# A third layer normalisation joined to the projections behind it, and slot logits multiplied quarter by quarter

## The chip, the cores and the metric

The kernel runs on one core of one Trainium2 chip. The metric is the device time of one launch in microseconds. Three runs of the kernel before gave 786.36, 783.07 and 786.14 us, a median of 786.14 us.

## The reference

The kernel computes a two-layer tower on 2048 tokens with 192 features, in float32:

```
h = embed(tokens)
h = h + softmax_attention(layernorm(h))        # 12 heads, causal
h = h + soft_mixture(layernorm(h))             # 8 experts x 4 slots
h = h + linear_attention(layernorm(h))         # 4 heads of 64, a running state
h = h + routed_experts(layernorm(h))           # 8 experts, 2 per token

soft_mixture(x): xn = x / |x|;  sp = slots / |slots| * scale;  logits = xn @ sp   # 32 slots
                 D = softmax over tokens;  C = softmax over slots
                 out = C @ (gelu(D.T @ xn @ W_down + b_down) @ W_up + b_up)
linear_attention(x): q = elu(x Wq)+1;  k = elu(x Wk)+1;  v = x Wv
                 S += k v^T;  z += k;  out = (q S / q z) @ Wo * sigmoid(x Wg)
```

## The kernel before, in words

The program is a row of blocks. Each block holds one instruction stream per engine, and a barrier of all engines stands between two blocks. Inside a block only semaphores order the engines. The tokens are 16 tiles of 128 rows (NT), in four quarters of 512 columns (NQ, QW). `h` and the normalised rows `xn` have tokens on the partitions; `xT` and `xl` hold the same rows turned, as a high part and the remainder (a split product of five matmuls takes their place for one exact one). The blocks that matter here, in order:

1. **Output of softmax attention** (`softmax_out`, L1178 to L1260). It adds to `h` and gathers the statistics of each tile.
2. **Second normalisation** (`layernorm`, L260 to L362, with `l2=True` and `slots`). VectorE first blanks and squares the slot weights (L1308 to L1311), finishes the statistics, waits for ScalarE's root (L327), makes the reciprocal (L296), and divides the slot weights in seven small instructions (L1320 to L1334) while ScalarE takes a second root. Then it normalises 14 tiles (L314); GpSimd does the last two (L282). ScalarE doubles the last 64 columns of each pair of tiles (L340), TensorE turns the pair into one PSUM bank (L357, L358), ScalarE copies it as the high part (L347), and VectorE subtracts that to get the low part (L319, L320). The count of the pairs done is `lows_made`. TensorE runs filler matmuls (`keep_busy`, L170) where it has nothing else to do: 22 at the start, 16 at the end. A tiny Sqrt on a spare column (L325) comes first on ScalarE and loads its function table.
3. **Slot mixture** (`slot_mixture`, L1337 to L1540). TensorE multiplies the logits of all quarters into one bank, 20 matmuls (L1487). ScalarE copies them (L1447). Then follows a chain of small steps over VectorE (L1395 to L1432), ScalarE and TensorE, with `d_maxes` (L1397), `d_sums` (L1407), `d_share` (L1416) and `d_shares` (L1422) among them, then 16 additions to `h` with statistics, and 16 fillers on TensorE. GpSimd meanwhile splits the weights of the next block's projections into high and low parts (L227, L229).
4. **Third normalisation** (`layernorm` again, without slots), ending with 16 fillers.
5. **Linear projections** (`linear_project`, L1543 to L1617). 16 units (k and q, two head pairs, four quarters) of five matmuls of 512 columns (L244) go through eight banks. ScalarE maps each with Exp and Relu (L1607, L1608), VectorE joins the two (L1597). After the units, the keys are turned back in 16 pairs of transposes (L1584), which ScalarE keeps (L1613), and 16 groups of five matmuls of 448 columns (L252) make values and gate, which ScalarE copies and maps with Sigmoid (L1615, L1616). All turns stand before all groups of rows.
6. **Linear attention**, the router and the experts, which the change leaves alone.

## Time and profile before

| | |
|---|---|
| median of three runs | 786.14 us |
| the profiled execution, its own time | 785.48 us |
| its span, first to last instruction | 783.6 us |
| mean granted clock of TensorE | 0.949 of 2.4 GHz |
| TensorE busy with matmuls | 703.0 us, 90% |
| VectorE busy | 539.3 us, 69% |
| ScalarE busy | 434.0 us, 55% |
| GpSimd busy | 95.9 us, 12% |

The span is what the profiler saw from the first to the last instruction, and the execution's own time has another 1.9 us around it. The busy shares are means over stages that differ. The blocks that the change touches lie between 425 and 523.8 us of the span, an eighth of it. PE stands for TensorE's matmuls, PEld for its weight loads, DVE for VectorE, ACT for ScalarE, POOL for GpSimd, SP for the queue that issues most DMAs. A row in order of time has the start, the length, and in brackets how long the engine had been idle before it and what released it. The starts of matmuls are the safer number, as their ends overlap.

### The profile page before, as it was taken

What the parts mean: (1) busy time and instruction counts of PE and PEld (TensorE: products, weight loads), DVE (VectorE), ACT (ScalarE), POOL (GpSimd) and SP (SyncE); (2) the same over time, 40 slices, a digit from 0 to 9 for tenths busy, and PEclk for the clock granted to TensorE, in tenths of its full rate; (3) what the DMA queues carried; (4) which work ended last, traced back from release to release, by engine and by line L of the source; (5) the groups of instructions that cost most, each with busy time, mean ns of one, the idle gap of its engine ahead of it and who ended that gap; (6) DMA issues with size and microseconds to landing.
All of it is one profiled execution on the core that took longest, in us unless ns stands there. A gap on an engine that the chain in (4) does not pass through costs nothing. (4 is left out here: it accounts for less than half of the span.)

```text
span 783.6 us, 13722 instructions
## 1 busy us (share of the span) xinstructions
PE 703.0 (90%) x5094; PEld 471.5 (60%) x5102; DVE 539.3 (69%) x1253; ACT 434.0 (55%) x908; POOL 95.9 (12%) x81
## 2 busy tenths in 40 slices
PE   5799788898999999999998878999989999999992
PEld 5476433343344343443366445889965899999992
DVE  5875989797999899985039667416667866666650
ACT  1555234555767777778963416952235745555540
POOL 3000000000000000000000301000000025555553
PEclk9999679598999999999999979999999999999996
DMA  7000000000000000000011000000013035665534
GB/s 189 0 2 8 2 2 2 0 3 3 2 1 3 1 3 1 2 2 3 1 24 35 18 0 11 1 1 2 2 35 117 30 94 106 119 123 102 106 41 101
DMA packets 29284, 25.41 MB, mean 32 GB/s; under 512 B 7480, under 2 KB 26942, under 8 KB 29118
## 3 DMA queue, kind: packets, MB, share of 16 engines
q1 hardware_dynamic: 19956, 18.20, 8.4%
q0 software_dynamic: 6912, 4.72, 5.5%
q10 hardware_dynamic: 2352, 1.63, 0.8%
q8 instruction: 42, 0.69, 0.4%
q14 instruction: 22, 0.18, 0.1%
HBM read 18.05 MB, written 7.86 MB: 33 GB/s over the span
## 5 line engine op out<-in xcount | busy, mean ns | idle before, releaser
L1133 DVE TENSOR_REDUCE pmax<-PS 128x1 f32<-128x512 f32 (+3 forms) x432 | 252.4, 651 | 30.1 <-PE PS L1059 17.9
L1172 ACT ACTIVATE probs<-PS 128x512 f32<-128x512 f32 x408 | 212.4, 611 | 95.9 <-PE PS L1093 64.2
L1119 PE MATMUL PS<-probs,v 128*32 128x512 f32 (+1 forms) x960 | 114.8, 560 | 1.5 <-ACT o L1175 1.4
L1059 PE MATMUL PS<-ks,qs 48*128 48x512 f32 (+2 forms) x480 | 104.3, 465 | 12.5 <-DVE pmax L1133 8.9
L1093 PE MATMUL PS<-qs,ks 50*128 50x512 f32 (+1 forms) x480 | 97.3, 443 | 10.7 <-DMA qs<-mT 5.7
L1059 PEld LDWEIGHTS PS<-ks,qs 48*128 48x128 f32 x480 | 47.1, 200 | 93.8 <-DVE pmax L1133 54.3
L2219 POOL DMA_INDIRECT row_sums<-expert_out,slot_index x48 | 75.6, 1575 | 113.8 <-DVE expert_out L2303 90.0
L1093 PEld LDWEIGHTS PS<-qs,ks 50*128 50x128 f32 x480 | 47.6, 198 | 49.4 <-ACT probs L1172 18.3
L2242 PE MATMUL PS<-moe_xin,wi_high 128*128 128x320 f32 x288 | 72.5, 316 | 1.4 <-PEq L1865 1.4
L2259 PE MATMUL PS<-wo_parts,hid_high 128*128 128x384 f32 x240 | 69.7, 360 | 1.1 <-DVE hid_low L2310 1.1
L2310 DVE SCALAR_TENSOR_TENSOR hid_low<-PS,hid_high 128x320 fp32r<-128x320 f32 x96 | 46.5, 490 | 22.9 <-ACT hid_high L2399 22.4
L2260 PE MATMUL PS<-wo_parts,hid_low 128*128 128x192 f32 x240 | 60.2, 251 | 0.0
L2242 PE MATMUL PS<-moe_xin,wi_low 128*128 128x320 f32 x192 | 58.5, 312 | 0.0
L282 POOL TENSOR_SCALAR xn<-h,mv,rstd 128x192 f32<-128x192 f32 x4 | 4.8, 1196 | 427.7 <-DVE rstd L311 403.4
L2399 ACT ACTIVATE hid_high<-PS 128x320 fp32r<-128x320 f32 x96 | 41.0, 436 | 23.5 <-PE PS L2242 22.6
L2242 PEld LDWEIGHTS PS<-moe_xin,wi_high 128*128 128x128 f32 x288 | 50.6, 192 | 1.7 <-issue 1.7
L1035 PE MATMUL PS<-masks 64*128 64x128 bf16 (+1 forms) x528 | 48.3, 258 | 0.0
L2259 PEld LDWEIGHTS PS<-wo_parts,hid_high 128*128 128x128 f32 x240 | 45.1, 188 | 1.4 <-DVE hid_low L2310 1.3
L2260 PEld LDWEIGHTS PS<-wo_parts,hid_low 128*128 128x128 f32 x240 | 45.8, 191 | 0.0
L2409 ACT ACTIVATE expert_out<-PS,slot_gates 128x192 f32<-128x192 f32 x40 | 16.8, 420 | 48.2 <-PE PS L2260 48.2
L1119 PEld LDWEIGHTS PS<-probs,v 128*32 128x32 f32 x960 | 20.0, 110 | 31.6 <-issue 18.1
L2242 PEld LDWEIGHTS PS<-moe_xin,wi_low 128*128 128x128 f32 x192 | 36.8, 192 | 0.0
(299 smaller groups left out, 1067.1 us busy)
## 6 DMA issues: line engine op xcount, KB each, us to landing
wo<-in_L_ffn_wo SPq DMA_DIRECT2D x8, 576.0 KB, 4.7
wi<-in_L_ffn_wi SPq DMA_DIRECT2D x8, 384.0 KB, 3.4
wi<-in_L_ffn_wi SPq DMA_DIRECT2D x16, 192.0 KB, 4.2
xn<-in_pe ACTq DMA_DIRECT2D x4, 384.0 KB, 6.4
row_sums<-h SPq DMA_DIRECT2D x2, 768.0 KB, 9.3
out<-row_sums SPq DMA_DIRECT2D x2, 768.0 KB, 6.0
qs<-mT SPq DMA_DIRECT2D x48, 4.0 KB
row_sums<-expert_out,slot_index POOLq DMA_INDIRECT x48, 3.6
```

Source lines behind the costliest of these rows:

```text
L1035: mm = nc.tensor.matmul(out, att["masks"][rows, 0, half, :], moving, start=False, stop=half == 1, skip_group_check=True)
L1059: mm = nc.tensor.matmul(k.PS[:, banks[i], at * width:(at + 1) * width], qs[rows, 2 * g + pair, qt * P:(qt + 1) * P], ks[rows, 2 * g + pair ...
L1093: mm = nc.tensor.matmul(k.PS[:, banks[i], at:at + n], ks[rows, 2 * g + pair, kt * P:(kt + 1) * P], qs[rows, 2 * g + pair, c * QW + start:c ...
L1119: mm = nc.tensor.matmul(k.PS[HROW * j:HROW * (j + 1), B_PV, start:start + cols], v[:, kt, row:row + HROW], probs[n % PROBS][:, j, at:at + ...
L1133: nc.vector.tensor_reduce(row[:, heads, kc], k.PS[:, bank, 0:width * len(pairs)].rearrange("p (a n) -> p a n", n=width), AX.X, ALU.max).th ...
L1172: nc.scalar.activation(dst, src, ACT.Exp, scale=SCALE).then_inc(exped, 1)
L2219: nc.gpsimd.indirect_dma_start(moe["sums"][half], bass.IndirectOffsetOnAxis(index[:, e, at:at + 1], 0), eo[:, e % 2, s, :], None, compute_ ...
L2242: last = mm(k.PS[:, n % RING, 0:SH], w[:, e % 2, at, cols], xin[:, e, part, rows], start=i == 0, stop=i == len(pairs) - 1)
L2259: mm(out, hh[:, t, rows], wop[:, e % 2, t].rearrange("p k d -> p (k d)"), start=t == 0, stop=False, skip_group_check=True)
L2260: last = mm(out[:, 0:D], hl[:, t, rows], wop[:, e % 2, t, 0, :], start=False, stop=t == NF - 1, skip_group_check=True)
L2310: nc.vector.scalar_tensor_tensor(hl[:, t, s * SH:(s + 1) * SH], k.PS[:, n % RING, 0:SH], 0.0, f(hh[:, t, s * SH:(s + 1) * SH]), ALU.max, A ...
L2399: nc.scalar.activation(hh[:, t, s * SH:(s + 1) * SH], k.PS[:, n % RING, 0:SH], ACT.Relu).then_inc(hid_high, 1)
```

## The change

In the second normalisation the squares of the slot weights move behind the reciprocal and its two followers, and the divisions behind the 14 normalisations. The logits' matmuls move out of the mixture: each quarter is multiplied when its four tiles are turned and subtracted, with three fillers behind each of the first three quarters; 17 fillers instead of 22 stand at the start. The Sqrt table is loaded at the end of the block before each normalisation. The third normalisation and the projections become one block, `normalise_project`. Its ScalarE loads the Exp table right after the root. TensorE has 8 fillers, then all turns of rows, then the units, now ordered by quarter, each of which waits for its quarter and for the bank that it overwrites. VectorE makes six pairs of low parts, then a join, the seventh, a join, the eighth, then the other joins. Turns of keys and groups of rows alternate tile by tile, each with its own count of freed banks, and VectorE copies the turned keys. The diff, cut to its core (the lines taken out of `linear_project` stand in the kernel above):

```diff
@@ -286,8 +286,6 @@
 
         @block.vector
         def _(dve):
-            if slots:
-                slots.square(dve)
             k.aggregate(dve, NT - 1)
             dve.wait_ge(k.mv_made, k.stat_count)
             nc.vector.tensor_scalar(k.ve[:, :], k.mv[:, :, 1], 1e-5, None, ALU.add).then_inc(small, 1)
...
@@ -301,7 +299,7 @@
                 nc.vector.tensor_tensor(k.ve[:, :], k.ve[:, :], k.rstd[:, :], ALU.mult).then_inc(small, 1)
                 if slots:
-                    slots.divide(dve)
+                    slots.square(dve)
 
                 dve.wait_ge(rooted, at("rooted", 2))
                 nc.vector.tensor_scalar(k.ve[:, :], k.sd[:, :], 1e-6, None, ALU.add).then_inc(small, 1)
...
@@ -313,6 +311,8 @@
                 nc.vector.tensor_scalar(k.xn[:, t, 0:D], k.h[:, t, :], k.mv[:, t, 0:1], k.rstd[:, t:t + 1],
                                         ALU.subtract, ALU.mult).then_inc(xn_made, 1)
+            if slots:
+                slots.divide(dve)
             for u in range(NT // 2):
                 cols = slice(2 * u * P, 2 * (u + 1) * P)
                 dve.wait_ge(high_made, at("high_made", u + 1))
...
@@ -321,15 +321,13 @@
 
         @block.scalar
         def _(act):
-
-            nc.scalar.activation(k.spare[:, :], k.cst[:, C_ONE:C_ONE + 1], ACT.Sqrt)
             act.wait_ge(small, at("small", 1))
             nc.scalar.activation(k.sd[:, :], k.ve[:, :], ACT.Sqrt).then_inc(rooted, 1)
-            if slots:
-                slots.root(act)
             if l2:
                 act.wait_ge(small, at("small", 4))
                 nc.scalar.activation(k.sd[:, :], k.ve[:, :], ACT.Sqrt).then_inc(rooted, 1)
+            if slots:
+                slots.root(act)
...
@@ -357,7 +355,18 @@
                 last.then_inc(turned, 1)
-            if fill[1]:
+            if slots:
+                te.wait_ge(slots.steps, SLOT_STEPS)
+                for c in range(NQ):
+                    te.wait_ge(lows_made, at("lows_made", 2 * c + 2))
+
+                    cols = slice((NQ - 1 - c) * NP, (2 * NQ - 1 - c) * NP)
+                    for i, (w, x) in enumerate(part_pairs(slots.high, slots.low, cols, k.xT, k.xl, slice(c * QW, (c + 1) * QW))):
+                        last = nc.tensor.matmul(k.PS[:, 0, :], w, x, start=c == 0 and i == 0, stop=c == NQ - 1 and i == 4)
+                    if c < NQ - 1:
+                        k.keep_busy(fill[1], 1)
+                last.then_inc(slots.multiplied, 1)
+            elif fill[1]:
                 te.wait_ge(lows_made, at("lows_made", 1))
...
@@ -1258,6 +1267,7 @@
                 nc.scalar.activation(oT[:, t % 2], k.PS[:, B_BACK + t % 2, 0:2 * P].rearrange("p (h n) -> p h n", h=2), ACT.Copy).then_inc(kept, 1)
+            nc.scalar.activation(k.spare[:, :], k.cst[:, C_ONE:C_ONE + 1], ACT.Sqrt)
...
         def _(act):
-            act.wait_ge(pe, T_LOGIT)
+            act.wait_ge(slots.multiplied, 1)
             nc.scalar.activation(logitT[:, :], k.PS[:, B_L, :], ACT.Copy).then_inc(ac, 1)
             act.wait_ge(dv, V_MAX)
...
@@ -1469,6 +1483,7 @@
             nc.scalar.activation(cT[:, :, :].rearrange("p j n -> p (j n)"), k.PS[:, B_L, :], ACT.Copy).then_inc(ac, 1)
             act.wait_ge(pe, T_Y)
             nc.scalar.activation(y[:, :], k.PS[:, B_XT, 0:D], ACT.Copy).then_inc(ac, 1)
+            nc.scalar.activation(k.spare[:, :], k.cst[:, C_ONE:C_ONE + 1], ACT.Sqrt)
 
         @block.tensor
...
@@ -1480,12 +1495,6 @@
                     last = nc.tensor.transpose(k.PS[:, bank, j * P:(j + 1) * P], x[:, j * P:(j + 1) * P], k.ident)
                 last.then_inc(pe, 1)
 
-            for c in range(NQ):
-
-                cols = slice((NQ - 1 - c) * NP, (2 * NQ - 1 - c) * NP)
-                for i, (w, x) in enumerate(part_pairs(slots.high, slots.low, cols, k.xT, k.xl, slice(c * QW, (c + 1) * QW))):
-                    last = mm(k.PS[:, B_L, :], w, x, start=c == 0 and i == 0, stop=c == NQ - 1 and i == 4)
-            last.then_inc(pe, 1)
             k.keep_busy(2, B_Y)
...
@@ -1540,18 +1549,29 @@
             k.keep_busy(16, 0)
-def linear_project(nc, k, w, lin, loads):
...
+def normalise_project(nc, k, w, lin, loads):
+    UNITS = NT // 2
+    EXPX = 2
+    expx = k.sb("exp_x", [P, EXPX, QW])
+    relu = k.sb("relu_x", [P, EXPX, QW])
...
-    units = [(m, pair, c) for m in "kq" for pair in range(NPAIR) for c in range(NQ)]
...
+    units = [(c, m, pair) for c in range(NQ) for m in "kq" for pair in range(NPAIR)]
     NU = len(units)
-    rest = [(what, t) for what in ("turn", "rows") for t in range(NT)]
     with nc.Block() as block:
         @block.sync
         def _(sp):
@@ -1560,61 +1580,121 @@
         @block.gpsimd
         def _(pool):
...
             nc.gpsimd.memset(lin["v"][:, :, :, D1:D1 + 1], 1.0)
+            pool.wait_ge(small, 2)
+            for t in range(NT - LATE, NT):
+                nc.gpsimd.tensor_scalar(k.xn[:, t, 0:D], k.h[:, t, :], k.mv[:, t, 0:1], k.rstd[:, t:t + 1],
+                                        ALU.subtract, ALU.mult).then_inc(late_made, 1)
         @block.tensor
         def _(te):
...
+            k.keep_busy(8, UNITS - 1)
+            for u in range(UNITS):
+                te.wait_ge(doubled, u + 1)
+                for i in range(2):
+                    x = k.xn[:, 2 * u + i, :]
+                    nc.tensor.transpose(k.PS[:, u, i * P:(i + 1) * P], x[:, 0:P], k.ident)
+                    last = nc.tensor.transpose(k.PS[:, u, (2 + i) * P:(3 + i) * P], x[:, P:2 * P], k.ident)
+                last.then_inc(turned, 1)
+            for n, (c, m, pair) in enumerate(units):
                 te.wait_ge(w[m].parts, 2)
+                te.wait_ge(lows_made, max(2 * c + 2, min(n, 7) + 1))
                 if n >= 8:
                     te.wait_ge(mapped, n - 7)
                 product_wx(nc, k.PS[:, n % 8, :], w[m].high, w[m].low, slice(pair * P, (pair + 1) * P),
                            k.xT, k.xl, slice(c * QW, (c + 1) * QW)).then_inc(made, 1)
...
+            te.wait_ge(w["vg"].parts, 2)
+            for t in range(NT):
+                for i, what in enumerate(("turn", "rows")):
+                    n = 2 * t + i
+                    if n < 8:
+                        te.wait_ge(mapped, NU - 7 + n)
+                    elif what == "turn":
+                        te.wait_ge(turn_kept, t - 3)
+                    else:
+                        te.wait_ge(rows_kept, t - 3)
+                    bank = n % 8
+                    if what == "turn":
+                        te.wait_ge(joined, 4 * (t // TPQ) + NPAIR)
+                        for pair in range(NPAIR):
+                            last = nc.tensor.transpose(k.PS[:, bank, pair * P:(pair + 1) * P],
+                                                       lin["kT"][:, pair, t * P:(t + 1) * P], k.ident)
+                    else:
+                        last = product_xw(nc, k.PS[:, bank, 0:DIM1 + D], w["vg"].high, w["vg"].low, slice(0, DIM1 + D),
+                                          k.xT, k.xl, slice(t * P, (t + 1) * P))
+                    last.then_inc(made, 1)
         @block.vector
         def _(dve):
...
+            v = nc.vector
+            k.aggregate(dve, NT - 1)
+            dve.wait_ge(k.mv_made, k.stat_count)
+            v.tensor_scalar(k.ve[:, :], k.mv[:, :, 1], 1e-5, None, ALU.add).then_inc(small, 1)
+            dve.wait_ge(rooted, 1)
+            v.reciprocal(k.rstd[:, :], k.sd[:, :]).then_inc(small, 1)
+            dve.wait_ge(small, 2)
+            for t in range(NT - LATE):
+                v.tensor_scalar(k.xn[:, t, 0:D], k.h[:, t, :], k.mv[:, t, 0:1], k.rstd[:, t:t + 1],
+                                ALU.subtract, ALU.mult).then_inc(xn_made, 1)
+            def low(u):
+                cols = slice(2 * u * P, 2 * (u + 1) * P)
+                dve.wait_ge(high_made, u + 1)
+                v.tensor_tensor(k.xl[:, cols], k.PS[:, u, 0:2 * P], k.xT[:, 0, cols].bitcast(F32), ALU.subtract)
+                v.tensor_tensor(k.xT[DB:P, 1, cols], k.PS[DB:P, u, 2 * P:4 * P], k.xT[DB:P, 1, cols].bitcast(F32), ALU.subtract).then_inc(lows_made, 1)
+            def join(n):
+                c, m, pair = units[n]
                 dve.wait_ge(mapped, n + 1)
...
+                v.scalar_tensor_tensor(lin[m + "T"][:, pair, c * QW:(c + 1) * QW], expx[:, n % EXPX, :], 1.0,
+                                       relu[:, n % EXPX, :], ALU.min, ALU.add).then_inc(joined, 1)
+            for u in range(UNITS - 2):
+                low(u)
+            for u in range(2):
+                join(u)
+                low(UNITS - 2 + u)
+            for n in range(2, NU):
+                join(n)
+            for t in range(NT):
+                dve.wait_ge(made, NU + 2 * t + 1)
+                v.tensor_copy(lin["k"][:, t, :], k.PS[:, 2 * t % 8, 0:DIM1]).then_inc(turn_kept, 1)
         @block.scalar
         def _(act):
+            act.wait_ge(small, 1)
+            nc.scalar.activation(k.sd[:, :], k.ve[:, :], ACT.Sqrt).then_inc(rooted, 1)
+            nc.scalar.activation(k.spare[:, :], k.cst[:, C_ONE:C_ONE + 1], ACT.Exp)
+            def double(u):
+                if 2 * u < NT - LATE:
+                    act.wait_ge(xn_made, 2 * u + 2)
+                else:
+                    act.wait_ge(late_made, 2 * u + 2 - (NT - LATE))
+                pair = slice(2 * u, 2 * u + 2)
+                nc.scalar.activation(k.xn[:, pair, D:2 * P], k.xn[:, pair, P:D], ACT.Copy).then_inc(doubled, 1)
+            double(0)
+            for u in range(UNITS):
+                if u + 1 < UNITS:
+                    double(u + 1)
+                act.wait_ge(turned, u + 1)
+                nc.scalar.activation(k.xT[:, :, 2 * u * P:2 * (u + 1) * P],
+                                     k.PS[:, u, :].rearrange("p (k n) -> p k n", k=2), ACT.Copy).then_inc(high_made, 1)
             for n in range(NU):
                 act.wait_ge(made, n + 1)
...
+                if n >= EXPX:
+                    act.wait_ge(joined, n - EXPX + 1)
+                nc.scalar.activation(expx[:, n % EXPX, :], k.PS[:, n % 8, :], ACT.Exp)
+                nc.scalar.activation(relu[:, n % EXPX, :], k.PS[:, n % 8, :], ACT.Relu).then_inc(mapped, 1)
+            for t in range(NT):
+                act.wait_ge(made, NU + 2 * t + 2)
+                ps = k.PS[:, (2 * t + 1) % 8, :]
+                nc.scalar.activation(lin["v"][:, t, :, 0:D1], ps[:, 0:DIM1].rearrange("p (h d) -> p h d", d=D1), ACT.Copy)
+                nc.scalar.activation(lin["gate"][:, t, :], ps[:, DIM1:DIM1 + D], ACT.Sigmoid).then_inc(rows_kept, 1)
 def linear_attention(nc, k, wo_loads, lin, loads):
@@ -2468,10 +2548,9 @@
                         softmax_out(nc, k, att, loads=[slots, mlp["loads"]])
             k.rows(1)
             w = {m: Weights(nc, k, f"w1_{m}", *(a[f"L1_attn_W{x}"] for x in m)) for m in ("k", "q", "vg")}
-            layernorm(nc, k, loads=w.values(), slots=slots, l2=True, fill=(22, 16))
+            layernorm(nc, k, loads=w.values(), slots=slots, l2=True, fill=(17, 3))
             with k.room():
                 slot_mixture(nc, k, slots, mlp, splits=w.values())
-            layernorm(nc, k, fill=(14, 16))
             with k.room():
                 lin = {
                     "qT": k.sb("lin_qT", [P, NPAIR, S]),
@@ -2483,7 +2562,7 @@
                 }
                 wo_loads = Loads(k.nc, k.sem("wo1_landed"), [(lin["wo"][:, :, :], a["L1_attn_Wo"].rearrange("(k p) o -> p k o", p=P))])
                 with k.room():
-                    linear_project(nc, k, w, lin, loads=[wo_loads])
+                    normalise_project(nc, k, w, lin, loads=[wo_loads])
                 with k.room():
                     linear_attention(nc, k, wo_loads, lin, loads=[wr_loads])
```

## Rows read from the trace of the kernel before

**Rows 1.** VectorE in order of time, second normalisation: start us, us, engine, line
```profile
426.75 0.25 DVE L296 RECIPROCAL rstd<-sd 128x16 f32<-128x16 f32 x1 [0.28 <-ACT sd L327]
...
427.34 0.16 DVE L1320 TENSOR_SCALAR slots_f<-slots_g 128x8 f32<-128x8 f32 x1
...
428.75 0.17 DVE L307 TENSOR_SCALAR ve<-sd 128x16 f32<-128x16 f32 x1
...
429.45 4.30 DVE L314 TENSOR_SCALAR xn<-h,mv,rstd 128x192 f32<-128x192 f32 x14
433.67 0.41 DVE L319 TENSOR_TENSOR xl<-PS,xT 128x256 fp32r<-128x256 f32 x1
...
440.38 0.43 DVE L320 TENSOR_TENSOR xT<-PS,xT 64x256 fp32r<-64x256 f32 x1
```

**Rows 2.** All engines in order of time, 441 to 446.2 us: the slot logits
```profile
441.12 0.47 PE L1487 MATMUL PS<-xT,slots_high 128*128 128x512 f32 x1 [1.08 <-PEq L271]
...
445.61 0.40 PE L1487 MATMUL PS<-xT,slots_low 128*128 128x512 f32 x1
...
446.05 0.60 ACT L1447 ACTIVATE slot_logitT<-PS 128x512 f32<-128x512 f32 x1 [8.82 <-PE PS L1487]
```

**Rows 3.** VectorE, then GpSimd in order of time, slot mixture
```profile
447.47 0.61 DVE L1397 TENSOR_SCALAR d_maxes<-mix,d_neg_max 128x4 f32<-128x4 f32 x1
...
449.44 0.22 DVE L1407 TENSOR_SCALAR d_sums<-mix,d_sum 128x4 f32<-128x4 f32 x1
...
450.52 0.22 DVE L1416 TENSOR_SCALAR d_share<-d_rise,d_inv 32x4 f32<-32x4 f32 x1
...
452.58 0.16 DVE L1422 TENSOR_TENSOR d_shares<-mix,PS 128x4 f32<-128x4 f32 x1 [0.97 <-PE PS L1506]
...
441.10 0.61 POOL L227 CAST w_k_high<-w_k 128x512 fp32r<-128x512 f32 x1 [9.20 <-SPq L1383]
...
443.72 1.30 POOL L229 TENSOR_TENSOR w_q_low<-w_q,w_q_high 128x512 fp32r<-128x512 f32 x1
...
445.98 2.07 POOL L229 TENSOR_TENSOR w_vg_low<-w_vg,w_vg_high 128x896 fp32r<-128x896 f32 x1
```

**Rows 4.** Busy by stage: length, PE, PEld, DVE, ACT, POOL, granted clock, DMA, GB/s
```profile
446.00:458.00 12.00, 8.98 (x85) 5.61 (x84) 5.93 (x18) 7.10 (x14) 2.05 (x1) 0.99 0.00 1
458.00:468.00 10.00, 6.75 (x41) 3.40 (x43) 8.10 (x40) 0.33 (x1) 0.00 (x0) 0.50 0.00 1
```

**Rows 5.** Groups by line, ScalarE's Sqrt table loads: busy, mean ns, idle before
```profile
L325 ACT ACT_TABLE_LOAD x2 | 2.6, 1283 | 13.9 <-PEq L1383 11.6 <-PEq L1194 2.3
```

**Rows 6.** All engines in order of time, third normalisation
```profile
472.03 0.25 DVE L296 RECIPROCAL rstd<-sd 128x16 f32<-128x16 f32 x1 [1.21 <-ACT sd L327]
...
473.13 0.31 ACT L340 ACTIVATE xn<-xn 128x128 f32<-128x128 f32 x1 [1.13 <-DVE xn L314]
...
479.51 3.40 PE L170 MATMUL PS<-filler,identb 128*128 128x512 bf16 x15
```

**Rows 7.** TensorE in order of time, then groups by line, projections
```profile
484.00 0.47 PE L244 MATMUL PS<-xT,w_k_high 128*128 128x512 f32 x1 [1.09 <-PEq L271]
...
502.26 3.99 PE L1584 MATMUL PS<-cst,lin_kT 128*128 128x128 f32 x32
506.08 0.47 PE L252 MATMUL PS<-w_vg_high,xT 128*128 128x448 f32 x1
506.40 0.36 PE L252 MATMUL PS<-w_vg_high,xl 128*128 128x448 f32 x1
...
522.51 0.37 PE L252 MATMUL PS<-w_vg_low,xT 128*128 128x448 f32 x1
...
L1607 ACT ACTIVATE exp_x<-PS 128x512 f32<-128x512 f32 x16 | 9.6, 600 | 0.9 <-PE PS L244 0.2
...
L1597 DVE SCALAR_TENSOR_TENSOR lin_qT<-exp_x,relu_x 128x512 f32<-128x512 f32 x8 | 5.5, 693 | 3.5 <-ACT relu_x L1608 3.5
...
L1584 PE MATMUL PS<-cst,lin_kT 128*128 128x128 f32 x32 | 4.0, 282 | 0.0
```

More of the change, by code:

```diff
@@ L1540, in _ @@
             k.keep_busy(16, 0)
[L1543 to L1546 removed]
+def normalise_project(nc, k, w, lin, loads):
[3 more added lines that the diff above has]
+    relu = k.sb("relu_x", [P, EXPX, QW])
+    small = k.sem("lin_small")
+    rooted = k.sem("lin_rooted")
+    xn_made = k.sem("lin_xn_made")
+    late_made = k.sem("lin_late_made")
+    doubled = k.sem("lin_doubled")
+    turned = k.sem("lin_rows_turned")
+    high_made = k.sem("lin_high_made")
+    lows_made = k.sem("lin_lows_made")
     made = k.sem("lin_made")
@@ L1573, in _ @@
                            k.xT, k.xl, slice(c * QW, (c + 1) * QW)).then_inc(made, 1)
-            for i, (what, t) in enumerate(rest):
-                if i < 8:
-                    te.wait_ge(mapped, NU - 7 + i)
-                else:
-                    te.wait_ge(kept, i - 7)
-                bank = i % 8
-                if what == "turn":
-                    te.wait_ge(joined, NPAIR * NQ)
-                    for pair in range(NPAIR):
-                        last = nc.tensor.transpose(k.PS[:, bank, pair * P:(pair + 1) * P],
-                                                   lin["kT"][:, pair, t * P:(t + 1) * P], k.ident)
-                else:
-                    te.wait_ge(w["vg"].parts, 2)
-                    last = product_xw(nc, k.PS[:, bank, 0:DIM1 + D], w["vg"].high, w["vg"].low, slice(0, DIM1 + D),
-                                      k.xT, k.xl, slice(t * P, (t + 1) * P))
-                last.then_inc(made, 1)
+            te.wait_ge(w["vg"].parts, 2)
@@ L1592, in _ @@
         @block.vector
         def _(dve):
-            for n, (m, pair, c) in enumerate(units):
-                dve.wait_ge(mapped, n + 1)
-                nc.vector.scalar_tensor_tensor(lin[m + "T"][:, pair, c * QW:(c + 1) * QW], expx[:, n % 2, :], 1.0,
-                                               relu[:, n % 2, :], ALU.min, ALU.add).then_inc(joined, 1)
+            v = nc.vector
+            k.aggregate(dve, NT - 1)
+            dve.wait_ge(k.mv_made, k.stat_count)
+            v.tensor_scalar(k.ve[:, :], k.mv[:, :, 1], 1e-5, None, ALU.add).then_inc(small, 1)
@@ L1607, in _ @@
-                nc.scalar.activation(expx[:, n % 2, :], k.PS[:, n % 8, :], ACT.Exp)
-                nc.scalar.activation(relu[:, n % 2, :], k.PS[:, n % 8, :], ACT.Relu).then_inc(mapped, 1)
-            for i, (what, t) in enumerate(rest):
-                act.wait_ge(made, NU + i + 1)
-                ps = k.PS[:, i % 8, :]
-                if what == "turn":
-                    last = nc.scalar.activation(lin["k"][:, t, :], ps[:, 0:DIM1], ACT.Copy)
-                else:
-                    nc.scalar.activation(lin["v"][:, t, :, 0:D1], ps[:, 0:DIM1].rearrange("p (h d) -> p h d", d=D1), ACT.Copy)
-                    last = nc.scalar.activation(lin["gate"][:, t, :], ps[:, DIM1:DIM1 + D], ACT.Sigmoid)
-                last.then_inc(kept, 1)
+                if n >= EXPX:
+                    act.wait_ge(joined, n - EXPX + 1)
```

13 lines of the change are left out of this document (5 added, 8 removed).

## The prediction

> **What bounds the kernel now.** I read three views: busy time and granted clock by stage, the order of the instructions on each engine around every edit, and the groups of the lines touched. The edits lie between 425 and 523.8 us of the span, and everything after waits for that stretch, so a microsecond saved there is a microsecond of the end. In it the bound changes hands. In the second normalisation VectorE has no gap from 429.45 to 440.81: 14 normalisations, then 16 subtractions [rows 1]. Then TensorE alone makes the slot logits, 441.12 to 446.0, while ScalarE has stood idle for 8.82 us [rows 2]. The slot mixture is a chain of short steps through three engines [rows 3]. In the last part of it the granted clock of TensorE stands at 0.50, the 1.2 GHz level, against 0.99 before [rows 4]. The third normalisation is again first VectorE, then a barrier; after it TensorE steps through the projections from 484.00 to 522.51 with hardly a pause, and is the bound [rows 5 to 7].
>
> **Slot logits by quarters.** The squares move behind the first small steps and the seven small divisions (427.34 to 428.75, 1.41 us) behind the 14 normalisations. So the normalisations begin 1.41 us earlier, at 428.04, but the subtractions still begin at 433.67: every microsecond has only changed its place in a queue with no gap. They end at 440.81 as now, 0.893 us a pair of tiles [rows 1]. That part alone is worth nothing. What pays is that three of four logit groups now run beside them. The first group starts when two pairs are subtracted, 433.67 + 2 x 0.893 = 435.46. A group takes 0.08 + 5 x 0.2325 = 1.24 us (19 steps from 441.12 to 445.61 are 4.49, and the first of them is longer [rows 2]); three filler matmuls between groups take 3 x 0.227 [rows 6]. The fourth group starts at 435.5 + 3 x 1.92 = 441.26, and its last matmul at 442.27, against 445.61. Its end, 0.40 later, is now the end of the block, and a barrier follows: 0.31 us from 440.81 to 441.12 [rows 1, 2]. ScalarE reads the logits at 442.97 instead of 446.05: 3.1 us earlier. Were it VectorE that ended last, 3.5; those are the bounds.
>
> **Sqrt table loads** of 1.28 us each go ahead of the blocks. ScalarE was idle 2.3 and 11.6 us before them [rows 5], which hides load and dummy (1.5 us) at both new places, under VectorE's last sums and statistics; were that cover gone, 1.5 each. Before the second normalisation it gains nothing as VectorE had other work. In the third, VectorE idled 1.21 us for the root, where with a loaded table it idled 0.28 [rows 1, 6]: 0.93 earlier for the reciprocal.
>
> **The weight splits meet the chain.** This term is a loss that the diff does not show. GpSimd splits the weights from the start of the mixture block, as before; but the chain used to start 4.95 us after them (446.05 against 441.10) and now starts with them. The row to see is d_maxes: 0.61 us for 4 columns where the same form, d_sums, took 0.22, and it ended at 448.08, with GpSimd's last subtraction (448.05) [rows 3]. So a VectorE tensor_scalar can be held until the GpSimd instruction ends. The Trainium skill, page "SBUF — State Buffer", section "Who interferes with whom", has a rule that speaks against this change: such a pair is an exclusive lock held for a whole instruction; by it this term is 1.3 us, without it 0. The trace agrees with it in the one collision it has.
> Counted from the start of the logits' copy, d_maxes stands at 1.42, d_sums at 3.39, d_share at 4.47 and d_shares at 6.53. GpSimd's subtraction of q stands at 2.62 to 3.92 and that of v and gate at 4.88 to 6.95 [rows 3]. d_maxes ends about where it did. d_sums is held until 3.95, 0.34 late; that puts d_share at 4.81, 0.07 before the long subtraction. It is a coin's throw; since GpSimd's queue has hardly a pause there, I take it as held until 6.98. VectorE then needs 0.87 (450.74 to 451.61) until it is free for d_shares: 7.85 instead of 6.53, 1.3 us late. Not held, nothing is lost, as d_shares waited 0.97 on TensorE. Bounds 0 and 1.3; taken 1.3.
>
> **Third normalisation and projections in one block.** With the root at 0.93 earlier, ScalarE now loads the Exp table before the first doubling: root from 470.87 to 471.07, load 1.28, dummy 0.2, so the first doubling starts at about 472.5 instead of 473.13, 0.6 earlier. ScalarE paces the transposes, so these end 0.6 earlier too: TensorE's next work, at 479.51, comes at 478.9. That was 15 fillers, the wait for the last subtraction and a barrier, until 484.00; now it is the first unit [rows 6, 7]. Gain 5.1. The units need 18.26 us of TensorE, old or new order, 1.14 each. Does VectorE keep up? Its six first subtractions are done at 475.6 + 6 x 0.893 = 481.0. Unit 0's mappings end at 478.9 + 1.14 + 1.2 = 481.3; a join takes 0.69, so the seventh subtraction is done at 482.9 and the eighth, after the second join, at 484.6. Unit 6 needs the seventh at 485.7, unit 7 the eighth: 1.1 us or more to spare. Queued behind them is the third join, 0.4 late, for which ScalarE waits; eight banks take that up [rows 7].
> After the units, turns and rows alternate. Now: 3.99 us of turns, then rows, last start 522.51, so 20.25 us from 502.26. A row's matmuls step 0.2065 (78 steps in 16.11), and the one change from turns to rows cost 0.32 instead, 0.11 more; the change into the turns shows no more than a usual step. New: 16 x (2 x 0.12 + 5 x 0.2065 + 0.11) = 22.1, last start 21.9 after the first: 1.6 us lost. Bounds: 0 if the change is hidden, and upward the first rival of the other sign below. The 16 key copies leave ScalarE for VectorE, which is idle there: 0, covered by TensorE's rows; were that cover gone, 16 copies of less than 0.6 each (512 columns take that [rows 7]), under 9.6 us. GpSimd's two late tiles come behind one short memset, done at the block's start; the weights of the last matrix are fetched by SP 14 us earlier with nothing behind them: 0. One barrier less is inside the 5.1.
>
> **Sum.** 3.1 - 1.3 + 5.1 - 1.6 = 5.3 us. The profiled execution took 785.48 us (span 783.6 and 1.9 around it), 0.66 below the median of 786.14. 785.48 - 5.3 = 780.2 us.
>
> **The rivals.**
> **No collision (0.22).** d_share slips in between two GpSimd instructions. For: only 0.07 us decides. Gain 6.6: 778.9 us.
> **The low clock comes earlier (0.20).** In the mixture the granted clock is 0.99 until 458 and then 0.50 for 10 us, after a stretch in which TensorE waited for others; the hold of d_share adds a wait of over 1 us in its middle. If the fall moves ahead of 453, about 3.75 us of TensorE's work (8.98 busy of 12, over 5 us) double; half lies beside other engines' waits: 1.9 us lost [rows 4]. 782.1 us. Against: the stretch before the fall holds still.
> **Alternating is dear (0.05), the slower side.** Place: the 32 changes between turns and rows. If at each one TensorE drained (a row's matmul takes 0.37 and steps 0.2065; a turn's 0.28) and nothing overlapped, a tile would take 5 x 0.37 + 2 x 0.28 = 2.4 us instead of 1.38. Half of that excess, 0.5 a tile, costs 8.0: 788.2 us. It decides from 5.3 / 16 = 0.33 us a tile. Against: one change shows 0.11, the other nothing [rows 7].
> **The quarters bring no overlap (0.05).** The change would not do what it says if units waited for all subtractions and joins: the block's 5.1 shrink to the 0.9 of the root. 784.4 us. Against: the 1.1 us to spare above.
> **A dearer table switch (0.02).** Each Sqrt load takes 1283 ns, and with one in its way VectorE waited no more than 1.21 us for the root [rows 5, 6]. If one blocked ScalarE for as long again, the Exp load now stands before the doublings, and all behind comes 1.3 late: 781.5 us. The Trainium skill, page "ScalarE: Activation LUTs", section "What ACT_TABLE_LOAD costs", gives 2.66 us in all with a drain; the trace does not bear the drain out.
>
> **How the numbers follow.** The forecast gets 0.40, the rivals 0.54, the rest (0.06) is mixtures. The range: no collision with VectorE-bound logits (3.5) and free alternation gives 3.5 + 5.1 = 8.6, 776.9 us; the clock's fall together with another 1.3 of small stalls gives 783.4 us. Half a per cent, 3.9 us, is about what a measurement of this kernel can tell from no change; the line is at 782.2. Faster by more: forecast, no collision, half of the clock case, some of the rest, less a little for unknowns: 0.73. Within: 0.22. Slower by more needs alternation at the upper end: 0.05.
>
> **What would show it.** Logits' copy near 443.0, four groups of five matmuls with fillers between them. d_share of about 2 us instead of 0.22, and d_shares about 7.9 after the logits' copy. No Sqrt load inside a normalisation. First projection matmul 5.1 plus 1.8 earlier than 484.00, near 477.1. 1.38 us from turn to turn; more than 1.7 would prove me wrong, as would a unit waiting for VectorE, or a granted clock of 0.50 before the mixture's last stage.

## The result, and the profile after

The changed kernel took 775.86 us (median of four runs, 773.25 to 777.23), the kernel before 786.25 in its four; the ratio is 0.9874, with a 95% interval of 0.984 to 0.9909. In a second comparison, on another chip, the ratio was 0.9876 (0.9854 to 0.9898). So it is faster by 9.9 us where 5.3 were forecast, and the time lies below the range that I gave. The profiled execution took 775.13 us with a span of 773.3, and the span is 10.3 less than before.

Where they went, stage by stage, is read from the starts of the same instructions in both traces:

| stage | before | after | gain | forecast |
|---|---|---|---|---|
| second normalisation's first step to the logits' copy | 21.00 | 17.70 | 3.3 | 3.1 |
| logits' copy to the third normalisation's first small step (L293; L1634 after) | 24.60 | 25.01 | -0.4 | -1.3 |
| that step to the first projection matmul | 13.35 | 7.90 | 5.45 | 5.1 |
| the 16 units | 18.26 | 18.28 | 0 | 0 |
| first turn of keys to the last row's start | 20.25 | 19.53 | 0.7 | -1.6 |
| linear attention, its memset to the router's | 60.00 | 59.99 | 0 | 0 |
| router to the first expert matmul | 40.47 | 40.11 | 0.36 | 0 |
| first expert matmul to the first scatter | 15.35 | 13.82 | 1.5 | 0 |
| upstream of the edits and the rest | | | -0.6 | 0 |

The step that parts the second row of the table from the third, VectorE in order of time, is this one, first in the kernel before and then in the changed one:

```profile
470.65 0.17 DVE L293 TENSOR_SCALAR ve<-mv 128x16 f32<-128x16 f32 x1
```

```profile
468.29 0.17 DVE L1634 TENSOR_SCALAR ve<-mv 128x16 f32<-128x16 f32 x1
```

The second normalisation of the changed kernel, VectorE in order of time (start, length, engine, line):

```profile
428.58 4.31 DVE L312 TENSOR_SCALAR xn<-h,mv,rstd 128x192 f32<-128x192 f32 x14
432.81 0.16 DVE L1334 TENSOR_SCALAR slots_f<-slots_g 128x8 f32<-128x8 f32 x1
...
434.21 0.42 DVE L319 TENSOR_TENSOR xl<-PS,xT 128x256 fp32r<-128x256 f32 x1
...
440.92 0.43 DVE L320 TENSOR_TENSOR xT<-PS,xT 64x256 fp32r<-64x256 f32 x1
```

Set beside [rows 1]: the normalisations start 3.00 us after the block's first step (425.58) instead of 4.40, but the first subtraction stands at 8.63 against 8.62. The divisions only changed places. The gain is on TensorE, as all engines in order of time show for the same kernel (compare [rows 2]):

```profile
436.11 0.47 PE L365 MATMUL PS<-xT,slots_high 128*128 128x512 f32 x1 [0.39 <-DVE xT L320]
...
441.47 0.58 PE L365 MATMUL PS<-xT,slots_high 128*128 128x512 f32 x1
...
442.58 0.40 PE L365 MATMUL PS<-xT,slots_low 128*128 128x512 f32 x1
...
443.28 0.60 ACT L1461 ACTIVATE slot_logitT<-PS 128x512 f32<-128x512 f32 x1 [6.93 <-PEq L271]
```

The fourth group starts 0.12 us after the last subtraction ends (441.35), and the copy 0.70 after the last matmul starts, as worked out. TensorE runs from group to group with hardly a gap, as forecast. But a group with its fillers takes 1.71 to 1.83 us and not 1.92, as the next group's first matmul starts only 0.03 us after the last filler. That, less 0.1 us at either end, makes the 0.2 by which this stage beat the forecast. The mixture, VectorE and then GpSimd (compare [rows 3]):

```profile
444.70 0.56 DVE L1411 TENSOR_SCALAR d_maxes<-mix,d_neg_max 128x4 f32<-128x4 f32 x1
...
446.63 0.54 DVE L1421 TENSOR_SCALAR d_sums<-mix,d_sum 128x4 f32<-128x4 f32 x1
...
448.03 0.22 DVE L1430 TENSOR_SCALAR d_share<-d_rise,d_inv 32x4 f32<-32x4 f32 x1
...
451.04 0.16 DVE L1436 TENSOR_TENSOR d_shares<-mix,PS 128x4 f32<-128x4 f32 x1 [1.92 <-PE PS L1515]
...
443.28 0.61 POOL L227 CAST w_k_high<-w_k 128x512 fp32r<-128x512 f32 x1 [12.24 <-SPq L1397]
...
448.10 2.10 POOL L229 TENSOR_TENSOR w_vg_low<-w_vg,w_vg_high 128x896 fp32r<-128x896 f32 x1
```

d_sums is held as foreseen, 0.54 us until GpSimd's subtraction of q is done. d_share comes 0.07 before the long one, is not held, and takes 0.22. d_shares is 1.2 late all the same (7.76 after the copy, not 6.53), but it waits for TensorE. The busy times by stage of the changed kernel say why (length, PE, PEld, DVE, ACT, POOL); the last three numbers of a row are the granted clock, the DMA share and GB/s:

```profile
448.00:452.00 4.00, 3.67 (x37) 2.23 (x39) 1.97 (x6) 1.79 (x3) 2.12 (x2) 0.57 0.01 4
458.00:466.00 8.00, 4.85 (x32) 2.19 (x26) 8.00 (x40) 0.81 (x2) 0.00 (x0) 0.57 0.00 1
```

The clock fell at 448.2 and stayed low to 451.6, under the 32 matmuls of L1511 (2.58 us instead of 1.51). Later it fell again, for 6.8 us where it had been low for 10.2 before [rows 4]. The joined block, VectorE, ScalarE and TensorE (compare [rows 6, 7]):

```profile
468.73 1.28 ACT L1669 ACT_TABLE_LOAD   x1
...
468.74 0.25 DVE L1636 RECIPROCAL rstd<-sd 128x16 f32<-128x16 f32 x1 [0.28 <-ACT sd L1668]
...
470.13 0.62 ACT L1677 ACTIVATE xn<-xn 128x128 f32<-128x128 f32 x2
...
476.19 0.48 PE L244 MATMUL PS<-xT,w_k_high 128*128 128x512 f32 x1
```

VectorE waits 0.28 us for the root, and the doublings start 0.12 after the load has ended, behind only the dummy. No unit waits for VectorE: TensorE has no gap between the first unit and the first turn. The first unit starts 0.02 us after the last transpose, where the first filler had stood 0.33 after it. That is most of the 0.35 by which this stage beat the forecast. And the end of the block, TensorE alone:

```profile
494.47 0.38 PE L1622 MATMUL PS<-cst,lin_kT 128*128 128x128 f32 x2
494.60 0.45 PE L252 MATMUL PS<-w_vg_high,xT 128*128 128x448 f32 x1
494.89 0.36 PE L252 MATMUL PS<-w_vg_high,xl 128*128 128x448 f32 x1
...
495.70 0.38 PE L1622 MATMUL PS<-cst,lin_kT 128*128 128x128 f32 x2
...
514.00 0.36 PE L252 MATMUL PS<-w_vg_low,xT 128*128 128x448 f32 x1
```

From turn to turn it is 1.23 us, not 1.38. The first row matmul starts 0.13 after the first of two transposes, so the second one runs inside the longer first step (0.29 instead of 0.20): together 0.22, which is two transposes and nothing for the change.

### The profile page after: what moved, and what is told of

Read it like the earlier page. It is cut to its first block and busy times, and to the rows that moved or that the text cites. A ratio compares the mean times of both kernels' runs of the same rounds, so it can differ in the third digit from the quotient of the medians.

```text
span 773.3 us, 13638 instructions
## 1 busy us (share of the span) xinstructions
PE 694.0 (90%) x5061; PEld 466.2 (60%) x5068; DVE 546.5 (71%) x1269; ACT 429.6 (56%) x893; POOL 95.6 (12%) x81
## 5 line engine op out<-in xcount | busy, mean ns | idle before, releaser
L1102 PEld LDWEIGHTS PS<-qs,ks 50*128 50x128 f32 x480 | 47.6, 199 | 49.4 <-ACT probs L1181 18.4
L282 POOL TENSOR_SCALAR xn<-h,mv,rstd 128x192 f32<-128x192 f32 x2 | 2.4, 1194 | 402.0 <-DVE rstd L309 402.0
L2383 DVE SCALAR_TENSOR_TENSOR expert_out<-PS,slot_gates,expert_out 128x192 f32<-128x192 f32 x40 | 16.0, 413 | 29.4 <-ACT expert_out L2489 29.4
```

The source lines that it names most:

```text
L1102: mm = nc.tensor.matmul(k.PS[:, banks[i], at:at + n], ks[rows, 2 * g + pair, kt * P:(kt + 1) * P], qs[rows, 2 * g + pair, c * QW + start:c ...
```

## The experiments

e1, e2, e9 and e11 ran six to twelve times. The others ran once, so they are read by their stages and not by their totals. The theory behind the forecast: stages are local and add up, a change between turns and rows costs TensorE 0.11 us, and GpSimd's splits hold the mixture's chain. The rivals: the change of kind costs nothing; the chain waits for others than VectorE; and what looks like the code's gain far from the edits is the clock of that execution.

**The two halves.** `e1_logits_only` is the changed kernel with the third normalisation and the projections as before:

```diff
...
+            layernorm(nc, k, fill=(14, 16))
...
-                    normalise_project(nc, k, w, lin, loads=[wo_loads])
+                    linear_project(nc, k, w, lin, loads=[wo_loads])
```

> The slot-logit half of the change alone (logits by quarters, slot arithmetic moved, Sqrt tables loaded a block early); the third normalisation and the projections stay two blocks. If the gains are local and add up: logits' copy 3.3 us earlier than before relative to the start of the second normalisation, mixture 0.4 longer, the reciprocal of the third normalisation 0.9 earlier, so 3.3 - 0.4 + 0.9 = 3.8 us less than before, ratio 0.995. Rival, a clock that falls at other places because the blocks moved: the stages up to the experts keep these lengths, and the total differs by up to 2 us either way. If the logits were worth nothing because VectorE bounds the block, ratio 0.999.

Ratio 0.9969 (0.9944 to 0.9993), 2.4 us, so just clear of no change, with the expected 3.8 inside the interval. Two stages came as expected: 17.47 us from the first small step to the copy (17.48 in the changed kernel, 19.76 before), and the reciprocal of the third normalisation 0.92 earlier. The third did not: the mixture took 24.63 us, not 0.4 more than the 24.60 before. The stretch at the start of the experts took 18.39 us here, 3.0 more than before, in code that is the same.

`e2_block_only` is the kernel before with `normalise_project` in the place of the two blocks, and a Sqrt at the mixture's end:

```diff
...
-            layernorm(nc, k, fill=(14, 16))
...
-                    linear_project(nc, k, w, lin, loads=[wo_loads])
+                    normalise_project(nc, k, w, lin, loads=[wo_loads])
```

> The other half alone (third normalisation and projections in one block, order turn and rows by tile, keys kept by VectorE); the second normalisation and the mixture as before, but for the Sqrt load at the mixture's end. If it is local: first projection matmul 8.1 us after the block's start instead of 13.6, units 18.3, last row's start 19.5 after the first turn instead of 20.25, together 6.2 us less, ratio 0.992. The granted clock in the mixture should then fall where it did before (near 458), as the splits again run ahead of the chain; if it falls near 449 all the same, the early fall of the changed kernel does not come from the logits' new place.

Ratio 0.9909 (0.9877 to 0.9941), 7.1 us against 6.2 expected. The stages, up to the first projection matmul, the units, and turns and rows: 7.91, 18.24 and 19.52 us. The clock fell at 458, as before. The product of the two ratios is 0.9878, the whole change 0.9874: the halves add up. The 0.36 us between router and experts go with this half (40.13 here, 40.49 in the other).

**Who brings the gain at the end of the block?** Three kernels differ from the changed one only in the order of turns and rows and in who keeps the keys. `e4_turns_first_scalar` is the old way inside the new block, `e5_keys_by_scalar` alternates with ScalarE keeping, `e3_turns_first_vector` has the turns in front with VectorE keeping.

```diff
-            for t in range(NT):
-                for i, what in enumerate(("turn", "rows")):
+            for n in range(2 * NT):
+                what, t = ("turn", n) if n < NT else ("rows", n - NT)
...
```

> The changed kernel with all turns of keys ahead of all groups of rows, kept by ScalarE, as the kernel before had it. My prediction's theory (each change between turns and rows costs 0.11 us and a turn 0.12): first turn to last row's start falls from 19.5 to about 18.2 us or, at least, does not rise. Rival, a change costs nothing and the long row of turns waits for the engine that keeps the keys: 20.2 us, 0.7 us more than in the changed kernel.

> The changed kernel with turns and rows alternating, but the turned keys kept by ScalarE instead of VectorE. ScalarE then has 0.28 + 0.6 us a tile beside 1.23 us of TensorE. If the engine that keeps the keys does not matter once turns alternate: period of a tile 1.23 us and 19.5 us in all, as in the changed kernel. If VectorE's keeping is what brought the gain: 20.2 us or more.

> The changed kernel with all turns ahead of all rows, the turned keys kept by VectorE. If the turns' row in front is paced by whoever empties its banks: VectorE needs 0.42 us for a tile's keys where TensorE turns one in 0.22 and ScalarE kept one in 0.28, and eight banks cover half, so first turn to last row's start is longer than the 20.25 of ScalarE's keeping, about 21. If a row of turns had its own price instead (0.24 a tile whoever keeps them): 20.25 again.

First turn to last row: 20.25 (e4), 19.52 (e5) and 21.29 us (e3). So the gain of 0.7 is the order's, the keeper is worth nothing when turns alternate, and in front VectorE's keeping costs another 1.0. TensorE in order of time, first of e4, then of e3:

```profile
493.77 3.99 PE L1620 MATMUL PS<-cst,lin_kT 128*128 128x128 f32 x32
497.59 0.47 PE L252 MATMUL PS<-w_vg_high,xT 128*128 128x448 f32 x1
```

```profile
494.29 1.91 PE L1620 MATMUL PS<-cst,lin_kT 128*128 128x128 f32 x16
496.81 2.75 PE L1620 MATMUL PS<-cst,lin_kT 128*128 128x128 f32 x16 [0.62 <-DVE lin_k L1661]
499.46 0.47 PE L252 MATMUL PS<-w_vg_high,xT 128*128 128x448 f32 x1
```

The first 16 transposes of e3 take 1.91 us. Then TensorE waits 0.62 for a bank, as VectorE's first copy stands behind its last join, and the rest go at the pace of the copies, 0.33 us a tile. In e4 the same wait is hidden in the 3.99: the starts of the first 21 transposes lie 0.11 us apart, and the later pairs take 0.28 each, as ScalarE's copies end 0.28 apart. From the starts of all matmuls of e4 and the changed kernel the 0.72 us can be parted: 0.42 in the turns (3.93 with the longer step behind them, against 3.51), and 0.30 in the rows, whose step is 0.2066 in the old order and 0.2028 in the new. Why the rows' step differs is open; in e3 it is 0.203 with the turns in front. `e12_two_by_two` then measured the price of a change by itself, with half as many:

```diff
-            for t in range(NT):
-                for i, what in enumerate(("turn", "rows")):
+            for p in range(NT // 2):
+                for i, (what, t) in enumerate((("turn", 2 * p), ("turn", 2 * p + 1), ("rows", 2 * p), ("rows", 2 * p + 1))):
...
```

> The changed kernel with two turns, then two groups of rows, so half as many changes between them. It measures the disputed price by itself. If a change had the 0.11 us of my prediction: 8 x 0.11 = 0.9 us less than 19.53, that is 18.65. If a change costs nothing of its own and only the first step of the rows is longer by what the turns before it overlap: 19.5 again, within 0.1, or a little more if turns next to each other wait.

19.64 us: no cheaper, 0.1 dearer. TensorE in order of time:

```profile
494.63 0.60 PE L1622 MATMUL PS<-cst,lin_kT 128*128 128x128 f32 x4
494.99 0.45 PE L252 MATMUL PS<-w_vg_high,xT 128*128 128x448 f32 x1
495.27 0.36 PE L252 MATMUL PS<-w_vg_high,xl 128*128 128x448 f32 x1
```

Four transposes take 0.36 up to the row's start and 0.08 of its longer step: 0.11 each. The change itself has no price here, and the 0.1 us is in the rows' step (0.204). At the single change of the old order it did have one: in e4 the first row starts a full 0.11 behind the last transpose, and its step is longer by 0.11 all the same. So my reading of that one change was right, and what fails is to take it for every change.

**The weight splits.** `e6_splits_early` has GpSimd split the weights in the second normalisation, behind the slot arithmetic:

```diff
...
+            if slots:
+                pool.wait_ge(slots.steps, SLOT_STEPS)
             for x in splits:
                 x.split(pool)
...
-            layernorm(nc, k, loads=w.values(), slots=slots, l2=True, fill=(17, 3))
+            layernorm(nc, k, loads=w.values(), splits=w.values(), slots=slots, l2=True, fill=(17, 3))
             with k.room():
-                slot_mixture(nc, k, slots, mlp, splits=w.values())
+                slot_mixture(nc, k, slots, mlp, splits=())
```

> The changed kernel with the weights split by GpSimd in the second normalisation, behind the slot arithmetic and beside VectorE's subtractions, which read PSUM and one SBUF operand. My prediction's theory (GpSimd holds VectorE's tensor_scalar): d_maxes 0.22 instead of 0.56, d_sums 0.22 instead of 0.54, and with a chain bound by VectorE d_shares 0.4 to 0.7 us earlier than the 6.5 after the logits' copy. Rival: d_shares waits for TensorE and ScalarE, so both become short and d_shares stays at 6.5. The subtractions keep their 0.89 a pair if they do not meet GpSimd.

VectorE in order of time:

```profile
445.82 0.23 DVE L1413 TENSOR_SCALAR d_maxes<-mix,d_neg_max 128x4 f32<-128x4 f32 x1
...
447.41 0.22 DVE L1423 TENSOR_SCALAR d_sums<-mix,d_sum 128x4 f32<-128x4 f32 x1
...
450.55 0.16 DVE L1438 TENSOR_TENSOR d_shares<-mix,PS 128x4 f32<-128x4 f32 x1 [0.89 <-PE PS L1517]
```

Both holds are gone, and d_shares stands 6.16 after the copy instead of 6.49; the mixture is 0.25 us shorter (24.37 against 24.62 in e4). The subtractions kept their 0.89 us a pair beside GpSimd, which split from 435.5 to 442.4. So the hold by GpSimd is real and on the path, but worth 0.3 us, and the kernel before had paid it too, in d_maxes. The one that the change added, in d_sums, is covered: VectorE waits for TensorE ahead of d_shares in any case, 0.97 us before, 0.64 in e4 and e8 with d_sums held. In e1, e4, e5, e7, e8, e12 and a repeat of the changed kernel d_shares stands at 6.49, against 6.53 before. And d_share takes 0.22 us in every trace.

**The tables.** `e7_sqrt_back` puts the Sqrt loads back to the start of both normalisations. The edit in the second one:

```diff
...
+            nc.scalar.activation(k.spare[:, :], k.cst[:, C_ONE:C_ONE + 1], ACT.Sqrt)
             act.wait_ge(small, at("small", 1))
...
```

> The changed kernel with the two Sqrt table loads back at the start of the normalisations. Theory: the third normalisation's reciprocal comes 1.38 instead of 0.45 after its first step, but the Exp load behind the root moves with it, so the first projection matmul comes 0.9 to 1.0 later (8.9 after the first step); in the second normalisation VectorE has the squares to do only after the reciprocal, so there too the root is late, and the logits' copy comes up to 0.9 later, not 0 as I had it for the kernel before. If VectorE had other work there: 0.

The third normalisation: 8.84 us to the first projection matmul, 0.93 more. The second: 18.40 to the logits' copy, 0.92 more. (The mixture between them took 23.79 us in this one trace, 0.83 less than in e4. That is the clock: it was low in the mixture for 6.8 us, not 10.2, and the fillers at its end came sooner.) I had costed that load at 0 "as VectorE had other work". That is true of the kernel before, where the squares stood in front; the change moves them behind the root, so the load has to move for the squares' new place to cost nothing. The two edits belong together.

**The overlap.** `e8_no_overlap` keeps one block, but lets every unit wait for all low parts, which come ahead of the joins:

```diff
-                te.wait_ge(lows_made, max(2 * c + 2, min(n, 7) + 1))
+                te.wait_ge(lows_made, UNITS)
...
```

> The changed kernel with units that wait for all eight low parts, and the low parts ahead of the joins: one block still, but no overlap. If the overlap is the gain: first projection matmul about 12.2 us after the block's first step (4.2 for the first subtraction, 7.2 for eight, and 0.8 ahead) instead of 7.9, so 4.3 of the 5.45 are overlap, and the rest the Sqrt load and the barrier.

12.25 us, as expected: 4.35 of the 5.45 are overlap. What I had not expected is the next stage, 20.96 us instead of 18.28. The first unit on TensorE, then busy by stage:

```profile
478.49 0.77 PE L244 MATMUL PS<-xT,w_k_high 128*128 128x512 f32 x1 [4.09 <-DVE xT L1646]
```

```profile
477.00:485.00 8.00, 6.51 (x17) 5.15 (x18) 2.66 (x6) 2.27 (x5) 0.00 (x0) 0.57 0.00 0
485.00:493.00 8.00, 8.00 (x37) 6.64 (x36) 4.33 (x7) 7.67 (x15) 0.00 (x0) 1.00 0.00 0
```

TensorE stood idle 4.09 us before the first unit, and the granted clock was at the 1.2 GHz level for 6.8 us, 5.8 of them behind the first unit's start. In the other ten traces with the joined block it stood at 1.00 over all units, and TensorE had no gap ahead of them. So the missing overlap costs 4.35 + 2.7 = 7.0 us, where the prediction's rival of no overlap reckoned 4.2. The kernel before has fillers in that gap; the joined block has none. That fillers would have kept the clock up in e8 was not run.

**The same kernels again.** Unaltered, for what belongs to the code and what to the execution:

> The changed kernel once more, unaltered, to see which differences are of the code and which of the execution. The stages that the code sets should repeat within 0.1 us: 17.5 us from the first step of the second normalisation to the logits' copy, 7.9 to the first projection matmul, 18.3 units, 19.5 turns and rows. What may differ is where the granted clock falls: d_shares at 6.5 or 7.8 after the logits' copy, first expert matmul to first result 13.8, 15.3, 16.9 or 18.4 us. Ratio to before 0.987 to 0.989. If the 1.5 us that the first trace gained at the start of the experts were of the code, this trace has 13.8 again.

> The kernel before once more, unaltered. Same question: 19.8, 13.35, 18.3, 20.25 us for the stages of the code. If the low clock at the start of the experts comes by the execution, the stretch from first expert matmul to first result (15.35 in the first trace) may be 13.8 or 18.4 here, and the total moves by as much.

The code's stages came back within 0.04 us: 17.47, 7.91, 18.28 and 19.52 after, 19.76, 13.34, 18.22 and 20.25 before. The changed kernel's d_shares was at 6.49 this time, so the early fall of the clock in the first trace is not the code's. And the start of the experts took 15.36 us in the changed kernel, as in both traces of before, where its first trace had 13.82. The rows (busy by stage) for ten microseconds there, of the changed kernel's first and second execution:

```profile
615.00:625.00 10.00, 9.63 (x67) 9.23 (x68) 6.66 (x22) 4.92 (x11) 0.00 (x0) 1.00 0.50 140
```

```profile
615.00:625.00 10.00, 10.00 (x61) 9.57 (x59) 6.47 (x21) 3.59 (x9) 0.00 (x0) 0.83 0.48 140
```

Over all traces that stretch took 13.8, 15.3 to 15.7, 16.9 or 18.4 us, the longer the more of it had the low clock (none of the 13.8, 10.2 us of the 18.4). That is also why e4's one execution, 774.67 us, lies below the changed kernel's median, though its turns and rows take 0.7 longer: it had 13.8 there. So 1.5 of the 10.3 us of the first pair of traces are not the change's. In the second pair that stretch is the same, and the spans differ by 9.6 us: 3.3 up to the logits' copy, -0.2 in the mixture, 5.4 up to the first unit, 0.7 in turns and rows, and 0.4 between router and experts.

**A faster version.** VectorE was idle for 0.60 us (1.22 in e4) at the mixture's end while TensorE finished its fillers. `e11_splits_fill12` has the early splits and 12 fillers:

```diff
-            k.keep_busy(16, 0)
+            k.keep_busy(12, 0)
...
```

> The changed kernel with the weight splits in the second normalisation and 12 instead of 16 fillers behind the mixture's additions, a candidate for a faster version. The splits give 0.25 us, as seen. The fillers ended 0.3 to 0.9 us after VectorE's last statistics; with 12 VectorE should end the block, at about 23.7 instead of 24.6 after the logits' copy. Together 1.1 us less than the changed kernel, ratio to before 0.986. Rival: with fewer fillers the clock stays at 0.50 into the third normalisation, whose transposes and first units double: 24.0 and then 8.5 or more to the first projection matmul, no gain or a loss.

The mixture took 23.39 us, 1.0 less than with the early splits alone (24.37 in e6), and 7.91 followed, so the clock was back in time. Ratio to before 0.9863 (0.9836 to 0.989), median 774.16 against 776.33 for the changed kernel. The intervals overlap: the stage is shorter, the total can't be told apart.

## Why the prediction was wrong

- **Sign and places held.** Both halves are faster, e1 only just, the places are those named, and the logits (3.3 for 3.1) and the joined block up to the first unit (5.45 for 5.1) came within 0.4 us. Of the slower cases only the earlier fall of the clock occurred, in the profiled execution and in e3, and it cost the mixture 0.4 us and not 1.9.
- **The step that failed** is the sum for the end of the block, "16 x (2 x 0.12 + 5 x 0.2065 + 0.11)", -1.6 us. It measured +0.7. I had read 0.11 us at the one change from turns to rows [rows 7] as the price of a change and multiplied it by 16, beside a turn's full 0.24. But when they alternate, the row starts 0.03 us after the second transpose, and the longer step stands for the time that this transpose still needs. And of the 0.12 a transpose in the old order a part was waiting for banks. Turn and longer step together are 0.22 us a tile, not 0.35. e4, e5 and e12 show it. Together with the rows' step, 0.203 us instead of the 0.2065 that I took over from the old order, that is 2.3 of the 4.6 us missed (9.9 against 5.3).
- **The term mis-sized** is the collision, taken at its upper bound of 1.3. The hold of d_sums was right in place and length. d_share slipped in, as my rival with 0.22 had it: my own sum put it 0.07 us ahead of the long subtraction, it measured 0.07, and in all nine traces with the splits in this place it came at 4.75 us after the copy, to 0.01, and was never held. So it was no coin's throw, and the sum as it stood was right. Where the clock did not fall early, d_shares came no later than before, and the mixture lost 0.03 us at most in five traces of the same code and 0.2 in the repeat. Another 1.3. In the first pair the mixture lost 0.4, but by the clock: d_shares 1.2 late, of which 0.4 came back by the end of the additions, the second fall being shorter, and 0.4 was hidden by the fillers at the end.
- **What was not in the sum**: 0.36 us between router and experts, in every kernel with the joined block and in none without. All engines' work there has the same times relative to its start, to within 0.04 us, until the barrier. Inside the barrier two of GpSimd's semaphore instructions stand 0.45 us apart in the three traces without the joined block, and 0.08 in the eleven with it, as in the other barriers nearby. Why is open.
- Logits and the first unit add 0.2 and 0.35. With 2.3, 1.3 and 0.36 that is 4.5 of the 4.6.
- **The range** was too narrow at the low end, though it allowed no collision and free alternation at once: it let the alternation cost nothing but not gain, as I had no term for what the old order lost.
- **The low clock as a rival** was right as a thing that happens, and its cause was wrong: d_share was not held in any trace, and yet the clock fell at 448 in e3 and in the first trace of the changed kernel, and in six others with the same code ahead of it did not. It moved other stretches by up to 4.6 us, in either direction. What sets it off is open.

## What to carry to other kernels

A step that is longer at a change of kind is not a price of that change until the steps on both sides are added up; vary the number of changes before multiplying it. Work that only refills banks belongs between longer work, not in front of it: in front, it went at the pace of whoever empties the banks. And an overlap can be worth more than the work it hides: in e8 its absence left TensorE idle for 4.09 us ahead of a stage that TensorE bounds, and that stage then began at the low clock, 2.7 us on top of 4.35.

## What the runs showed of the hardware

- A VectorE tensor_scalar of four columns takes 0.22 us alone and 0.54 to 0.61 when it meets a GpSimd instruction that reads SBUF; subtractions with one operand in PSUM keep 0.89 us a pair beside the same instructions. The Trainium skill, page "SBUF — State Buffer", section "Who interferes with whom", says both, and the traces agree. The hold ended with the GpSimd instruction under way, though the next one stood right behind it: d_sums ended at 447.17, GpSimd's subtraction of q at 447.15, and its next instruction is recorded from 447.09.
- An Exp load in front of work cost its 1.28 us and no more (468.73 to 470.01, then the dummy at 470.02). The 2.66 us that the Trainium skill gives on the page "ScalarE: Activation LUTs", section "What ACT_TABLE_LOAD costs", appear nowhere in these traces: where nothing else held it, the next instruction started 0.01 us after the load.
- A 128x128 float32 transpose on TensorE steps 0.11 us. Where the two alternate, a matmul of 448 columns starts 0.03 us after the transpose ahead of it, and has 0.29 us to the next start instead of 0.20. In the one place of the old order where transposes that wait for banks came before it, it started 0.11 after and its step was longer by 0.11 too.
- The same code, executed again, has its low-clock stretches elsewhere. At the start of the experts the same code took from 13.8 to 18.4 us over these traces, a spread of nearly half of what this whole change is worth.
